# Key tiles, first scores and row turns at three stage boundaries of a fused attention and expert kernel

## What was changed

The banks of the key, value and context tiles of a half rotate as 4, 2, 3 in place of 2, 3, 4. The first key tile waits only for the split rows; the second and third wait for query tiles 14 and 15 (counted from 0). The scores of head n wait for query tile n, or for the first 14 tiles, whichever is more. Rows 0 to 3 are turned after 3, 6, 9 and 11 projection tiles in place of 4, 7, 10 and 12. The five fillers ahead of the first q/k tile are gone.

```diff
-WARM = {"head": 12, ("x_turn", 0, 1): 3, ("q", 0, 0): 4, "qk": 5, "swap": 4, ...
+WARM = {"head": 12, ("x_turn", 0, 1): 3, ("q", 0, 0): 4, "swap": 4, ...
@@ steps_ffn
     for i in range(HB):
         yield from take(wo, 2)
         yield fetch
-        yield from take(wo, 1)
+        yield from take(wo, 1 if 0 < i < HB - 1 else 0)
         yield ("turn", i)
@@ Plan.__init__
-                self.job[key], self.job_bank[key] = n + 1, 2 + at % 3
+                self.job[key], self.job_bank[key] = n + 1, (4, 2, 3)[at % 3]
@@ bank_of
                 if j - first_job >= 3:
                     pe.wait_ge(sem("dve_j"), j - 3)
+                elif j == first_job:
+                    pe.wait_ge(sem("dve_xt"), HB * (half + 1))
                 else:
-                    pe.wait_ge(sem("dve_q"), NH * (half + 1))
-                    pe.wait_ge(sem("dve_xt"), HB * (half + 1))
+                    pe.wait_ge(sem("dve_q"), NH * half + NH - 2 + j - first_job)
@@ attention, the scores
                         pe.wait_ge(sem("dve_j"), plan.job["k", b, g])
-                        pe.wait_ge(sem("dve_q"), NH * (half + 1))
+                        pe.wait_ge(sem("dve_q"), NH * half + max(NH - 2, 2 * g + h + 1))
@@ qk
-            if (h, n) == (0, 0):
-                pe.wait_ge(sem("act_yt"), KD + (n - 2) % 4 + 1)
-                keep_warm(banks[0], WARM["qk"])
             w = unit("f")
```

More of the change, by code:

```diff
@@ L52 @@
 DOWN_ROWS = ((0, 4), (4, 4), (8, 3))
-WARM = {"head": 12, ("x_turn", 0, 1): 3, ("q", 0, 0): 4, "qk": 5, "swap": 4, "vrow": 7, "scores": 4, ("turn", 3): 2, ("po", 0, 0): 3,
+WARM = {"head": 12, ("x_turn", 0, 1): 3, ("q", 0, 0): 4, "swap": 4, "vrow": 7, "scores": 4, ("turn", 3): 2, ("po", 0, 0): 3,
         ("elog", 0): 3}
```

## The computation

```python
# x: (8, 100, 512); ctx: (8, 361, 256); all float32
def _L0_xattn_ref(text_hidden, vision_tokens, vision_mask, Wq, Wk, Wv, Wo):
    q = (text_hidden @ Wq)      # 16 heads of 128
    k = (vision_tokens @ Wk)    # 8 key heads of 128, each for two query heads
    v = (vision_tokens @ Wv)
    scores = einsum('bhtd,bhsd->bhts', q, k) / scale
    attn = softmax(where(mask, scores, -inf))
    return einsum('bhts,bhsd->bhtd', attn, v).reshape(...) @ Wo

# _L0_ffn_ref: rms norm, q/k/v with bias, rope, causal attention of 16 heads of 32, wo,
# rms norm, router with top 2 of 8 experts (352 wide), and a shared expert (1408 wide)
x = x + tanh(g_xattn[0]) * _L0_xattn_ref(_layernorm(x), ctx_1024, mask, Wq, Wk, Wv, Wo)
x = x + tanh(g_ffn[0]) * _L0_ffn_ref(_layernorm(x), ...)
```

## Baseline

| what | before |
|---|---|
| median of 3 runs | 933.66 us |
| profiled execution, its own time | 933.32 us |
| its span | 931.5 us |
| TensorE busy | 903.3 us, 97% |
| VectorE / ScalarE / GpSimd busy | 635.5 / 558.9 / 322.6 us |
| share of the chain that ended last: TensorE / VectorE / DMA | 68% / 14% / 8% |
| granted clock, 12 to 16 us and 16 to 20 us | 0.50 and 0.75 |
| granted clock, 55 to 59.6 us and 466 to 468.3 us | 1.00 and 1.00 |
| VectorE busy, 478 to 484 us | 5.86 of 6.00 us |

### Its profile

One profiled execution on the slowest core, in us unless ns is written; L12 is line 12 of the kernel. 1 busy time (PEld: TensorE's weight loads), 2 busy tenths in 40 slices (PEclk: granted clock), 3 DMA queues, 4 the chain that ended last, 5 costly groups with the idle time before them and its releaser, 6 DMA issues.

```text
span 931.5 us, 16531 instructions
## 1 busy us (share of the span) xinstructions
PE 903.3 (97%) x5915; PEld 844.4 (91%) x5915; DVE 635.5 (68%) x1482; ACT 558.9 (60%) x1448; POOL 322.6 (35%) x344
## 2 busy tenths in 40 slices
PE   7999999999999999999999999899999999999996
PEld 7989999999998999999987877789999999999896
DVE  3557777663446777674287895757595989988864
ACT  3666666663555666664332776755436778778761
POOL 3432323335551222234643542335401232424121
PEclk8999999999999999999999999999999999999999
DMA  5733720006450000001642111114438999999975
GB/s 151 222 94 107 201 83 2 6 18 172 143 160 20 17 1 1 2 12 47 168 115 86 48 52 53 46 60 113 122 95 284 285 343 311 324 314 321 298 199 152
DMA packets 112762, 122.22 MB, mean 131 GB/s; under 512 B 9888, under 2 KB 77928, under 8 KB 112681
## 3 DMA queue, kind: packets, MB, share of 16 engines
q1 hardware_dynamic: 97806, 98.80, 33.9%
q0 software_dynamic: 5184, 12.13, 6.0%
q10 hardware_dynamic: 9690, 10.24, 3.9%
HBM read 110.72 MB, written 19.07 MB: 139 GB/s over the span
## 4 chain that ended last, share of the span: by engine, by line
PE 68%; DVE 14%; DMA 8%; ACT 4%; issue 3%; POOL 1%; SPq 0%; ACTq 0%; DVEq 0%; POOLq 0%
PE bank L2074 61%; PE bank L2222 4%; DVE we L1357 3%; DMA eraw<-in_L_ffn_w_gate_e_dram 2%; DMA eraw<-in_L_ffn_w_down_e_dram 1%; DMA raw<-in_L_xattn_Wq_dram 1%; DVE wf L1357 1%; DMA sums<-s_sum 1%; DMA raw<-s_unit 1%; ACT we L930 1%; PE bank L2415 1%; POOL wx L1926 1%; DVE sm L1583 1%; DMA X<-in_x_dram 1%; DVE stat L1619 1%
## 5 line engine op out<-in xcount | busy, mean ns | idle before, releaser
L1943 POOL TENSOR_SCALAR SC<-SC,mx,anyv 100x361 f32<-100x361 f32 x128 | 81.4, 647 | 211.9 <-DVE mx L1468 200.9
L1357 DVE TENSOR_TENSOR we<-eraw,we 128x704 fp32r<-128x704 f32 (+2 forms) x140 | 107.5, 799 | 22.2 <-ACT we L930 16.7
L930 ACT ACTIVATE we<-eraw 128x704 fp32r<-128x704 f32 (+2 forms) x140 | 96.5, 718 | 35.9 <-DMA eraw<-in_L_ffn_w_gate_e_dram 17.5
L1926 POOL TENSOR_TENSOR wx<-raw,wx 128x512 fp32r<-128x512 f32 x64 | 83.8, 1318 | 72.8 <-ACT wx L916 72.6
L1926 POOL TENSOR_TENSOR wf<-raw,wf 128x512 fp32r<-128x512 f32 x54 | 71.6, 1331 | 106.0 <-ACT wf L916 106.0
L2074 PE MATMUL bank<-H2h,wf 128*128 128x400 f32 x352 | 100.2, 351 | 0.0
L1046 ACT ACTIVATE SC<-SC,mx 100x361 f32<-100x361 f32 x128 | 75.4, 593 | 29.1 <-DVE mx L1464 28.3
L1357 DVE TENSOR_TENSOR Kl<-bank,Kh 128x362 fp32r<-128x362 f32 x64 | 34.1, 534 | 60.3 <-ACT Kh L1004 60.2
L1357 DVE TENSOR_TENSOR QOl<-bank,QOh 128x200 fp32r<-128x200 f32 (+1 forms) x96 | 41.4, 432 | 46.0 <-ACT QOh L959 36.0
L2074 PE MATMUL bank<-XTh,wx 128*128 128x400 f32 x256 | 71.5, 353 | 1.1 <-POOL wx L1926 1.0
L916 ACT ACTIVATE wf<-raw 128x512 fp32r<-128x512 f32 x100 | 61.8, 629 | 17.8 <-DMA raw<-s_unit 8.7
(11 more groups left out here) (291 smaller groups left out, 2733.9 us busy)
## 6 DMA issues: line engine op xcount, KB each, us to landing
raw<-s_unit SPq DMA_DIRECT2D x60, 256.0 KB
eraw<-in_L_ffn_w_gate_e_dram SPq DMA_DIRECT2D x40, 352.0 KB
eraw<-in_L_ffn_w_up_e_dram SPq DMA_DIRECT2D x40, 352.0 KB
eraw<-in_L_ffn_w_down_e_dram SPq DMA_DIRECT2D x40, 256.0 KB
raw<-in_L_xattn_Wq_dram SPq DMA_DIRECT2D x32, 256.0 KB
raw<-in_L_xattn_Wo_dram SPq DMA_DIRECT2D x32, 256.0 KB
eraw<-in_L_ffn_w_down_e_dram SPq DMA_DIRECT2D x20, 192.0 KB
s_unit<-in_L_ffn_w_sh_gate_dram SPq DMA_DIRECT2D x11, 256.0 KB, 3.9
```

Source lines behind the costliest of these rows:

```text
L930: eng.activation(weights("e", u)[0:rows, 0, 0:n], eraw[u % 6][0:rows, 0:n], ACT.Copy).then_inc(sem("act_e"), 1)
L1357: return eng.tensor_tensor(o, src, f32(hi), ALU.subtract)
L1926: eng.tensor_tensor(w[:, 1, :, :], raw[plan.raw[stream, u] % 4][:, :, :], f32(w[:, 0, :, :]), ALU.subtract).then_inc(sem("pool_w"), 1)
L1943: eng.tensor_scalar(sc, sc, m[:, 3, h:h + 1], anyv[:, b:b + 1], ALU.mult, ALU.mult).then_inc(sem("pool_p"), 1)
```

## On the chip

New time over old: 0.9962, so close to no change.

| what | before | after |
|---|---|---|
| median | 933.72 us (8 runs) | 930.12 us (8 runs) |
| lowest to highest | 931.96 to 934.49 us | 928.13 to 931.88 us |
| ratio, 95% interval | | 0.9962 (0.9949 to 0.9975) |
| span of the profiled execution | 931.5 us | 928.0 us |
| TensorE busy | 903.3 us | 901.6 us |

The kernel is 3.6 us faster; the interval allows 2.3 to 4.8 us. The difference is small beside the spread of single executions (about 2.5 to 4 us from lowest to highest), so the places are read from distances inside a trace, always from the start of one matmul to the start of another, and not from the span alone.

A forecast was written before the change was run, and what follows sets the result against it. TensorE was taken to bound the kernel at all three places, busy for 97% of the span. The terms 0.1 + 1.25 + 1.8 sum to 3.15 us, so 933.66 becomes 930.5 us, between 929.3 and 932.4.

The forecast's parts named there:

- First attention: Start of first attention: key tile about 1.4 us sooner, scores still near 59.6 behind table loads; 0 to 0.2, taken 0.1 us.
- Second attention: Start of second attention: no table load follows the 1.20 us wait, so key tiles and scores move together; 1.2 to 1.3 us.
- Row turns: Into the feed-forward part: last projection tile covers the turned row's round trip, q/k tile follows at once; 1.8 us.
- Nothing taken off for the parts behind: Behind the boundaries: VectorE, nearly full from 478 us, could keep a little; nothing subtracted, left to the range's upper end.
- The way to a slower kernel, a falling clock: Gap ahead of first scores and removed fillers lower the granted clock; once at each place gives 936.5 us; slower: chance 0.04.

## Afterwards

### Why the prediction was right, and where it was off

The prediction was 3.15 us less, 930.5 us; measured were 3.6 us less, 930.12 us, with an interval of 2.3 to 4.8 us. The main cause is that two round trips, for which TensorE stood waiting at a boundary between stages, are now covered by matmuls that had to be done anyway: 1.89 us at the change from the output projection to the feed-forward part, and 1.47 us at the start of the second attention. The change's waits and banks alone took 931.64 us beside 933.11 for the kernel before, its earlier row turns and missing fillers alone 931.61 beside the same 933.11, 1.5 us less each. Each trace shows its own boundary shortened by these amounts and the other as it was. The ratio of the first of the two has an interval of 0.9968 to 1.0003, which does not exclude no change, so for it the trace is the evidence.

- **First attention, put at 0.1 us: 0.00.** The prediction said that the first key tile would start sooner and the first scores would not, because ScalarE evicts that tile only behind two table loads. Before and after the change the scores start 4.98 us behind the last query matmul. When the changed kernel also had the two loads ahead of the last two query evictions, the distance fell to 3.24 us and it took 929.0 us beside 934.3 for the kernel before, so these loads were indeed what held the scores. The Trainium skill, "ScalarE: Activation LUTs", section "What ACT_TABLE_LOAD costs", has about 1283 ns for the load and 1380 ns more for a drain, some 2.66 us for each switch. The trace agrees with the first, 1.28 us, and shows no drain of that size in this place: from the start of the first load to the first key tile's eviction it is 2.90 us for both loads and two small tanh operations (54.88 to 57.78).
- **Second attention, put at 1.25 us: 1.47.** The mechanism was right and the term too small. It was read from the idle time in front of the key tile (1.20 us), which counts from the modelled end of the matmul before. Start to start the key tile came 1.55 us after the last query matmul and now comes 0.18 after it, 1.37 less; the other 0.10 us is that the key tiles themselves take 3.01 us where they took 3.11, as the first matmul behind a wait was the longer one (0.43 us against 0.33).
- **Row turns, put at 1.8 us: 1.89.** The prediction held that the last projection tile, about 2.2 us, is as long as the row's way through the transposes, ScalarE and VectorE. It was: that way took 2.21 us before (466.00 to 468.21, the end of VectorE's split) and 2.22 after (461.62 to 463.84), and the q/k matmul started 0.34 us after that end (464.18), 0.18 behind the projection's last matmul. So the margin was thin but enough, and nothing of the wait was left. The prediction took 0.13 us off the 1.93 it had read (466.34 to 468.27) for that margin. In fact 0.04 was missing, counted from the first projection matmul of the half to the q/k matmul: 42.52 us before, 40.63 after.
- **Nothing taken off for the parts behind: right, as far as the traces can tell.** The fear was that VectorE, nearly full from 478 us on, would keep part of the gain. From the first q/k matmul to transposes in the attention of the feed-forward part it took 70.00 us before and 69.91 after, and 69.92 to 70.02 in the four other traces in which the clock did not fall at this boundary. From there to the end the six need between 393.2 and 395.9 us, the kernel before 393.2 and the changed one 393.9, with falls of the clock of different depth and place (0.85 in 605 to 610 us before, 0.50 there with only the row turns and fillers changed). A loss of half a microsecond in that last stretch can't be seen.
- **A term that the prediction did not have: 0.17 us.** It lies between the first scores of the first half and the last query matmul of the second (219.81 us before, 219.64 after), and comes with the banks and waits; its cause is open.
- **The way to a slower kernel, a falling clock: real, but not here.** The prediction let the fillers and the gap ahead of the first scores cost 3 us each if the clock fell, and said that the idle time there does not grow. By the rows it did grow, from 1.29 us ahead of the key tiles to 1.62 ahead of the scores, and still the granted clock stayed at 1.00. The fillers were a different matter. Taken out alone, with the row still turned late, they left TensorE idle for 1.77 us, the granted clock was 0.50 and 0.64 in 468 to 472 us of the one trace of that kernel, and it took 935.3 us beside 933.1. The change has no wait left in that place, and its clock stays at 1.00 there. The prediction named this danger but treated the 1.30 us of fillers and the 0.63 us of waiting as one sum; it is one only when both go.

The sum of the distances, 3.53 us, is nearer to the measured 3.6 us than the predicted 3.15 is, but the interval (2.3 to 4.8 us) holds both.

### What to carry to other kernels

Before a gap is counted as a gain, look for the wait that ends next on the same path: here the first attention gave nothing back until two table loads of ScalarE were moved, while the same edit in the second one gave all of it. Measure from an anchor ahead of everything that moves: right at the row turns' boundary the gain looks like 1.94 us (2.28 less the 0.34 of the turn itself), and from the first projection matmul it is 1.89. Price a gap from start to start of the matmuls around it, not by its idle row. Fillers in front of a wait cost nothing while the wait lasts and may hold the clock up. Take them out only together with the wait they cover: taken out alone, with the wait still there, they made the kernel 2.2 us slower here, and kept without the wait they cost 1.04 us. When single executions differ by microseconds, compare a stretch that starts and ends at the same instructions: here the 70 us behind the boundary repeat within 0.11 us in six traces, where the whole times of one kernel spread by 2.5 to 4 us.

### What the runs showed of the hardware

The granted clock does not follow from the length of one gap alone. TensorE was idle for 1.77 us at 465.6 us with the fillers out, and the granted clock of 468 to 470 us was 0.50, that is 1.2 GHz. With a gap of 1.62 us ahead of the first scores, the three traces that have it (the change, its banks and waits alone, the change with the fillers back) all show 1.00 in 56 to 62 us. The changed kernel's windows there:

```profile
56.00:62.00 6.00, 4.38 (x25) 3.88 (x25) 2.83 (x9) 3.64 (x10) 0.00 (x0) 1.00 0.16 46
```

And a shorter gap was followed by a fall. Ahead of the transposes in the attention of the feed-forward part TensorE waits for VectorE in every trace, 1.06 us in the kernel before (538.27) and 1.04 in the changed one (534.09). In the trace of the kernel before the clock is 0.57 in the four microseconds from 540 us; in the changed one it stays at 1.00, with VectorE 3.86 of 4.00 us busy in both. First the kernel before, then the changed one, each from some two microseconds behind that wait:

```profile
540.00:544.00 4.00, 4.00 (x18) 3.97 (x17) 3.86 (x11) 3.62 (x18) 0.67 (x2) 0.57 0.22 66
```

```profile
536.00:540.00 4.00, 3.66 (x28) 3.10 (x28) 3.86 (x11) 3.93 (x19) 0.67 (x2) 1.00 0.22 66
```

So the same stretch of program, with the same wait, fell in one execution and not in another. A fall also costs less where TensorE is not the limit: here, with VectorE nearly full, the next 55.49 us (538.27 to 593.76) are 0.23 longer than in the changed kernel (534.09 to 589.35), while the fall behind the first q/k tile cost 1.55.

What made the difference between the gap of 1.77 us and that of 1.62 was not tried. The Trainium skill, "TensorE: Matmul & The Clock Gate", section "What's actually happening", says that a monitor of how busy TensorE has recently been sets its clock, and that the point at which it looks is not tied to the kernel's start. The fall to 0.50 behind the idle time agrees with the first. The second would fit with one wait that is followed by a fall in one trace and not in another, but no run here moves that point, so none shows it.
